# A four-layer gated cross-attention kernel: softmax maxima moved into spare rows of the key and query stacks in two layers, and GpSimd's early work reordered

## What was changed

GpSimd zeroes the stacks before it sends the constant rows of the first layer, and those wait for the context to land; the constant rows of the other layers wait for the first batch's scores. There are five stack slots instead of four. In every layer GpSimd issues the query stacks of batches 1 and 3 and SyncE those of batches 0 and 2. In layers three and four (L = 2 and 3, `NEAR`) the second matmul of `shifted` is gone: the maxima's halves are written by four DMAs a batch into rows 7 and 11 of each block of the query stack, beside key-stack rows that hold the constant; `shifted` and what follows it run four steps later there (`later`). Some semaphores are merged. The diff, cut:

```diff
+SLOTS = 5
+FIRST = (1, 3)
+NEAR = (2, 3)
+def later(L):
+    return 4 if L in NEAR else 0
...
+        def stack_queries(queue, L, b, landed):
+            c, i = divmod(b, BC)
+            cols = slice(P * i, P * (i + 1))
+            q, slot = qscr[c].rearrange("p (g t) -> p g t", g=NG)[:, :, cols], b % SLOTS
+            for j in range(4):
+                rows = slice(32 * j, 32 * (j + 1))
+                queue.dma_start(SQ[rows, slot, j, :].rearrange("p (g t) -> p g t", g=NG), q[rows]).then_inc(landed, 16)
...
-                load(L, 0, "q")
+                for b in (0, 2):
+                    stack_queries(sp, L, b, stack_in[b % SLOTS])
...
-                    sp.wait_ge(st_done, units0 + 4 * (b - BC + 1))
+                    if b >= SLOTS:
+                        sp.wait_ge(st_done, units0 + 4 * (b - SLOTS + 1))
...
+            def first_stacks(L):
+                seen, job = UNITS * L, query_job(L, 0)
+                if L > 0:
+                    pool.wait_ge(pv_done, seen)
+                for j in (job, job - 1):
+                    pool.wait_ge(p_put[j % 2], 48 * (j // 2 + 1))
+                pool.wait_ge(zeroed, ZEROED[L])
+                for b in FIRST:
+                    stack_queries(pool, L, b, first_in[b // 2])
...
-            order(pool.memset(ID[:], 0.0))
+            pool.memset(ID[:], 0.0)
+            pool.memset(NHL[:], 0.0)
+            order(pool.memset(SELW[:].rearrange("p h t -> p (h t)").bitcast(F32), 0.0))
+            zero_stacks()
+            pool.dma_start(SEL[:], a["select"]).then_inc(ld_sel, 16)
+            pool.wait_ge(ld_ctx, 16)
+            constant_rows(kscr[0:NC], "k_const", NC, scr_init)
+            constant_rows(qscr, "q_const", NC, scr_init)
...
-            constant_rows(kscr[NC:NL * NC], "k_const", (NL - 1) * NC, scr_rest)
...
+            first_stacks(0)
...
+            pool.wait_ge(s_done, 4)
+            constant_rows(kscr[NC:NL * NC], "k_const", (NL - 1) * NC, scr_rest)
...
+            def maxima_rows(L):
+                for b in range(NB):
+                    seen = NB * L + b
+                    pool.wait_ge(nm_lo, seen + 1)
+                    for j in range(4):
+                        if b >= 2:
+                            pool.wait_ge(st_done, UNITS * L + 4 * (b - 2) + j + 1)
+                        pool.dma_start(SQ[32 * j + 7:32 * j + 12:4, b % SLOTS, j, :], NMR[8 * j:8 * (j + 1), b % 4, :]
+                                       ).then_inc(max_in[j][b % 2], 16)
...
-                    if j == 0:
+                    if L in NEAR:
+                        pe.wait_ge(max_in[j][b % 2], 16 * (NB // 2 * NEAR.index(L) + b // 2 + 1))
+                    elif j == 0:
                         pe.wait_ge(nm_lo, batches0 + b + 1)
...
-                        pe.matmul(dst[:, cols], SK[:, slot, cols], SQ[:, slot, j, cols], start=L != 2, stop=False)
-                        mm = pe.matmul(dst[:, cols], SELW[:, NG * j + g, :],
-                                       NHL[:, b % 2, :], start=False, stop=True)
+                        mm = pe.matmul(dst[:, cols], SK[:, slot, cols], SQ[:, slot, j, cols], start=L != 2, stop=L in NEAR)
+                        if L not in NEAR:
+                            mm = pe.matmul(dst[:, cols], SELW[:, NG * j + g, :],
+                                           NHL[:, b % 2, :], start=False, stop=True)
...
-                for n in range(STEPS):
+                for n in range(STEPS + wait):
...
-                    if 0 <= n - ST_LAG < UNITS:
-                        shifted(n - ST_LAG)
+                    if 0 <= n - ST_LAG - wait < UNITS:
+                        shifted(n - ST_LAG - wait)
...
+                if L in NEAR and j == 3:
+                    order(ins)
+                    both = NM2[:, b % 2, :].rearrange("p (j r g) -> p j r g", j=4, r=2)
+                    ins = dve.tensor_copy(both[:, :, 1, :], both[:, :, 0, :])
```

More of the change, by code:

```diff
@@ L139, in due, with stacked @@
     return b if off == 0 and 0 <= b < NB else None
+SLOTS = 5
[3 more added lines that the diff above has]
+    return 4 if L in NEAR else 0
+def stacked(L, b):
+    slot = b % SLOTS
+    per_layer = len(range(slot, NB, SLOTS))
+    return 80 * (L * per_layer + b // SLOTS + 1) - 64 * (L + 1) * (slot in FIRST)
 def earlier(L):
@@ L184, in flamingo @@
         VA = VAF[:, 0:VA_N].rearrange("p (h d) -> p h d", d=DK + 1)
-        SK = sb("SK", [P, 4, CT], F16)
-        SQ = sb("SQ", [P, 4, 4, CT], F16)
+        SK = sb("SK", [P, SLOTS, CT], F16)
+        SQ = sb("SQ", [P, SLOTS, 4, CT], F16)
+        NMR = sb("NMR", [2 * NH, 4, P], F16)
+        LOWC = sb("LOWC", [2 * NH, 1])
+        NMZ = sb("NMZ", [2 * NH, 4, P], F16)
         XN = SQ[:].rearrange("p s j t -> p (s j t)").bitcast(F32)[:, 0:NB * P].rearrange("p (b d) -> p b d", b=NB)
@@ L208, in flamingo @@
         NM = sb("NM", [P, 2, NH])
+        NM2 = sb("NM2", [P, 2, 2 * NH])
         NHL = sb("NHL", [P, 2, P], F16)
@@ L296, in flamingo @@
         mscr = nc.dram_tensor("mscr", (2, NC, CT), F16, kind="Internal").ap()
-        ld_w, ld_ctx, ld_x, ld_small, ld_wo, ld_l2 = (
-            sem(n) for n in ("ld_w", "ld_ctx", "ld_x", "ld_small", "ld_wo", "ld_l2"))
+        ld_w, ld_ctx, ld_x, ld_small, ld_l2 = (
+            sem(n) for n in ("ld_w", "ld_ctx", "ld_x", "ld_small", "ld_l2"))
         ld_moe = sems("ld_moe", 6)
-        ld_mask, ld_fc, ld_rhs, ld_sel = sem("ld_mask"), sem("ld_fc"), sem("ld_rhs"), sem("ld_sel")
+        ld_mask, ld_fc, ld_sel = sem("ld_mask"), sem("ld_fc"), sem("ld_sel")
         scr_init, mask_put, mask_rows = sem("scr_init"), sem("mask_put"), sem("mask_rows")
@@ L314, in flamingo @@
         v_mm, v_out, v_ones = sem("v_mm"), sem("v_out"), sem("v_ones")
-        xn_ready, xt_mm, xt_hi, xt_lo = (sems(n, 9) for n in ("xn_ready", "xt_mm", "xt_hi", "xt_lo"))
-        stack_in, zeroed = sems("stack_in", 4), sem("zeroed")
+        xn_ready = sems("xn_ready", 9)
+        xt_mm, xt_hi, xt_lo = ({i: sem(f"{n}{i}") for i in used} for n, used in (
+            ("xt_mm", (0, 1, 2, 4, 5, 6, 7, 8)), ("xt_hi", (0, 1, 2, 4, 6, 7)), ("xt_lo", (0, 1, 2, 4, 5, 6, 8))))
+        stack_in, zeroed = sems("stack_in", SLOTS), sem("zeroed")
+        low_rows, big_rows = sem("low_rows"), sem("big_rows")
+        first_in = sems("first_in", 2)
+        max_in = [sems(f"max_in{j}_", 2) for j in range(4)]
         s_done, max_done, nt_done, nm_hi, nm_lo = (
@@ L383, in _, with stack_keys @@
             put_keys(0, 0)
-            def load(L, b, sides="kq"):
+            def stack_keys(L, b):
                 c, i = divmod(b, BC)
                 cols = slice(P * i, P * (i + 1))
[L389 to L395, removed]
+                k, slot = kscr[L * NC + c].rearrange("p (g t) -> p g t", g=NG)[:, :, cols], b % SLOTS
+                sp.dma_start(SK[:, slot, :].rearrange("p (g t) -> p g t", g=NG), k).then_inc(stack_in[slot], 16)
             for L in range(NL):
@@ L400, in _ @@
                     sp.wait_ge(mask_rows, 16 * 2 * NC)
+                    sp.wait_ge(big_rows, 32)
                 if L > 0:
@@ L408, in _ @@
                 for b in range(BC):
-                    load(L, b, "k")
+                    stack_keys(L, b)
                 put_queries(L, 0)
@@ L412, in _ @@
                 sp.wait_ge(zeroed, ZEROED[L])
-                load(L, 0, "q")
+                for b in (0, 2):
+                    stack_queries(sp, L, b, stack_in[b % SLOTS])
                 if L == 0:
-                    load(L, 1, "q")
                     put_keys(0, 1)
-                    for b in range(2, BC):
-                        load(L, b, "q")
                     load_experts(0)
-                    put_queries(L, 1)
+                put_queries(L, 1)
+                if L == 0:
                     load_experts(1)
[L422 to L425, removed]
                 for b in range(BC, NB):
@@ L433, in _ @@
                         put_keys(L + 1, chunk_at(K_PUTS[L], b))
-                    sp.wait_ge(st_done, units0 + 4 * (b - BC + 1))
+                    if b >= SLOTS:
+                        sp.wait_ge(st_done, units0 + 4 * (b - SLOTS + 1))
                     if i == 0:
                         wait_written(stack_job(0, c) if L == 0 else query_job(L, c))
-                    load(L, b)
+                    stack_keys(L, b)
+                    stack_queries(sp, L, b, stack_in[b % SLOTS])
                     if L == 0 and b < 2 * BC:
@@ L490, in _ @@
             pool.memset(VA[:, :, DK:DK + 1], 1.0).then_inc(v_ones, 1)
+            pool.wait_ge(ld_sel, 16)
+            pool.tensor_copy(SELW[0:LO_AT + NH, :, :], SEL[:].rearrange("p (h o) -> p h o", o=1).to_broadcast((LO_AT + NH, NH, P))
+                             ).then_inc(sel_wide, 1)
+            first_stacks(0)
+            pool.dma_start(MKI[:], a["mask1"]).then_inc(ld_mask, 16)
+            pool.dma_start(MK8W[:], a["mask3"]).then_inc(ld_mask, 16)
+            pool.wait_ge(s_done, 4)
```

(86 more changed lines are left out.)

44 lines of the change are left out of this document (17 added, 27 removed).

## What the kernel has to compute

```python
for L in range(4):
    q, k, v = proj(layernorm(x)), proj(ctx), proj(ctx)          # 16 heads of 8
    s = einsum('bhqd,bhkd->bhqk', q, k) / sqrt(8)
    s = where(mask_L, s, -inf)                                   # layers 2, 3, 4
    x = x + tanh(g_xattn[L]) * (softmax(s) @ v) @ Wo
    x = x + tanh(g_ffn[L]) * ffn_L(layernorm(x))
# ffn: 9 GELU experts; int8 MLP; 16-bit fixed-point gated MLP; int8 product
```

## Where the time went without the edit

| what | value |
|---|---|
| time before, median of 3 (lowest to highest) | 913.9 us (913.82 to 915.3) |
| profiled execution: its own time, its span | 913.97 us, 912.2 us |
| TensorE matmul busy | 698.0 us (77%), 9148 matmuls |
| VectorE busy | 700.8 us (77%) |
| ScalarE busy | 521.4 us (57%) |
| GpSimd busy | 115.4 us (13%) |
| matmuls that add the maxima, all layers | 1024, 154.9 us busy, 222 ns each |
| largest TensorE share of the chain that ended last | 55%; VectorE 26% |

### One profiled run, no edit

One profiled execution on the slowest core, in us unless ns is written; L12 is line 12 of the kernel. 1 busy time (PEld: TensorE's weight loads), 2 busy tenths in 40 slices (PEclk: granted clock), 3 DMA queues, 4 the chain that ended last, 5 costly groups with the idle time before them and its releaser, 6 DMA issues.

```text
span 912.2 us, 23228 instructions
## 1 busy us (share of the span) xinstructions
PE 698.0 (77%) x9148; PEld 547.8 (60%) x9148; DVE 700.8 (77%) x1816; ACT 521.4 (57%) x931; POOL 115.4 (13%) x108
## 2 busy tenths in 40 slices
PE   0288898699999999789877838999959006599971
PEld 0166677467777777677764717888844005478751
DVE  6888876787797979887886756666577988677758
ACT  0445686799999999466545423555527212266541
POOL 4331185100000000114600000000010400000000
PEclk9999999899999999999998879999979557699995
DMA  6446330100000000143301001222010000222201
GB/s 226 141 145 202 88 94 14 24 2 1 2 2 20 7 23 15 31 119 100 79 18 24 1 22 49 72 72 78 20 24 0 1 0 0 58 66 66 49 2 46
DMA packets 90109, 45.68 MB, mean 50 GB/s; under 512 B 73033, under 2 KB 87538, under 8 KB 89618
## 3 DMA queue, kind: packets, MB, share of 16 engines
q1 hardware_dynamic: 88482, 39.27, 15.7%
q0 software_dynamic: 1520, 4.94, 1.7%
HBM read 30.53 MB, written 16.39 MB: 51 GB/s over the span
## 4 chain that ended last, share of the span: by engine, by line
PE 55%; DVE 26%; issue 8%; ACT 4%; DMA 3%; SPq 2%; POOL 0%; DVEq 0%; ACTq 0%; POOLq 0%
PE bank L573 7%; PE bank L575 7%; PE bank L574 7%; PE bank L705 6%; PE bank L626 5%; PE bank L692 5%; PE bank L693 5%; DVE NM L1443 3%; PE bank L750 3%; PE bank L946 2%; PE bank L927 2%; PE bank L724 2%; PE bank L625 2%; SPq L395 1%; PE bank L691 1%
## 5 line engine op out<-in xcount | busy, mean ns | idle before, releaser
L1109 ACT ACTIVATE PR<-bank 128x512 f32<-128x512 f32 x256 | 151.4, 592 | 151.9 <-PE bank L693 150.6
L1443 DVE TENSOR_REDUCE NM<-bank 128x4 f32<-128x512 f32 x256 | 173.2, 680 | 43.2 <-PE bank L626 41.9
L692 PE MATMUL bank<-SQ,SK 128*128 128x128 f16 x1024 | 155.1, 222 | 0.2 <-ACT PR L1109 0.2
L693 PE MATMUL bank<-NHL,SELW 128*128 128x128 f16 x1024 | 154.9, 222 | 0.0
L626 PE MATMUL bank<-SK,SQ 128*128 128x128 f16 x1024 | 114.3, 227 | 29.9 <-DMA SQ<-qscr 15.6
L133 DVE SCALAR_TENSOR_TENSOR REGION<-REGION,HS 128x512 f16<-128x512 f32 x144 | 104.3, 762 | 27.9 <-ACT REGION L1138 27.2
L626 PEld LDWEIGHTS bank<-SK,SQ 128*128 128x128 f16 x1024 | 82.1, 102 | 51.1 <-DVE NM L1443 17.3
L1131 ACT ACTIVATE REGION<-bank,EXPERTS 128x512 f32<-128x512 f32 x144 | 108.3, 779 | 6.1 <-PE bank L575 5.3
L573 PE MATMUL bank<-REGION 128*128 128x128 f16 x576 | 99.8, 221 | 4.3 <-DVE REGION L133 3.9
L692 PEld LDWEIGHTS bank<-SQ,SK 128*128 128x128 f16 x1024 | 101.6, 99 | 1.6 <-ACT PR L1109 1.2
L693 PEld LDWEIGHTS bank<-NHL,SELW 128*128 128x128 f16 x1024 | 101.5, 99 | 0.2
(11 more groups left out here) (289 smaller groups left out, 1467.6 us busy)
## 6 DMA issues: line engine op xcount, KB each, us to landing
SK<-kscr SPq DMA_DIRECT2D x64, 128.0 KB, 2.6
SQ<-qscr SPq DMA_DIRECT2D x256, 32.0 KB, 2.2
kscr<-PJH SPq DMA_DIRECT2D x32, 128.0 KB, 2.1
qscr<-PJH SPq DMA_DIRECT2D x32, 128.0 KB, 2.1
REGION<-up_w_in SPq DMA_DIRECT2D x3, 768.0 KB, 5.3
REGION<-down_w_in SPq DMA_DIRECT2D x3, 768.0 KB, 5.3
kscr<-PJL SPq DMA_DIRECT2D x16, 128.0 KB, 2.1
qscr<-PJL SPq DMA_DIRECT2D x16, 128.0 KB, 2.1
```

Of the source, the lines that this page charges most:

```text
L692: pe.matmul(dst[:, cols], SK[:, slot, cols], SQ[:, slot, j, cols], start=L != 2, stop=False)
L693: mm = pe.matmul(dst[:, cols], SELW[:, NG * j + g, :], NHL[:, b % 2, :], start=False, stop=True)
L1109: act.activation(PR[:, m % 4, :], bank[2 + m % 2][:], ACT.Exp, scale=float(DK) ** -0.5).then_inc(exp_done, 1)
L1443: dve.tensor_reduce(NM[:, b % 2, 4 * j:4 * j + 4], bank[n % 2][:].rearrange("p (g t) -> p g t", g=NG), AX.X, ALU.max, negate=True).then_in ...
```

## A guess before measuring

TensorE was taken to set the pace in layers three and four. Gains of 15 + 11 - 6 + 3 + 3 = 26 us gave 888 us, taken as 890, between 877 and 905, with chance 0.88 of faster.

## On the chip

Run time went down by 2.4%.

The changed kernel takes 892.83 us (median of 4 runs, 891.96 to 894.63) beside 914.44 us for the kernel before (4 runs): ratio 0.9759, 95% interval 0.9734 to 0.9784. The prediction was 890 us, with a range of 877 to 905.

A forecast was written before the change was run, and what follows sets the result against it.

The forecast's parts named there:

- The worth of the matmuls: Layers three and four: 256 matmuls, 15.0 us of TensorE time removed in each; 15 us back in three, 11 in four.
- TensorE's share in the middle of a layer: TensorE busy 80.00 of 80 us mid layer three, 70.2 of 75 us in layer four; taken to set the pace.
- VectorE's share, rising towards 0.86: Layer four: with matmuls gone, VectorE's share rises towards 0.86 and some TensorE savings turn into waits; 11 us counted.
- The charge for the lag: Layers three and four: pipelines four steps longer, four score-only units at head, four exponential-only at end; 3 us a layer.
- the fourth row landing 4.7 us after the maxima are split: GpSimd's DMAs of maxima: 0.585 us per issue, 2.3 us landing; six units of over 1 us each keep them off the path.
- the way to a slower kernel: GpSimd's four DMAs at 1.75 us each pace 32 batches at 7 us, not about 6; near 940 us; slower chance 0.08.
- The start: Context load (8.87 us) and first query stack (6.59 us) stop sharing DMA engines with constant rows; 3 us counted.
- The second issuing queue: Start of each later layer: two queues issue the first stacks; 1 us each, 3 us in the sum.

## Review

### Why the prediction was right, and which of its terms were not

**The time and the direction were right**: 892.83 us measured for 890 forecast, from 914.44. The main cause is the one named, the 512 matmuls taken out of layers three and four. The kernel before with these matmuls left out and nothing in their place took 896.16 us, ratio 0.9807 to the kernel before; the changed kernel with them put back took 911.53, ratio 0.9969, against 0.9759 without them, some 19 us. The second cause is GpSimd's zeroing placed first: alone it gave 908.89 us beside 916.27, ratio 0.9913.

**The worth of the matmuls was put too high.** The prediction counted 256 matmuls of 58.5 ns, 15.0 us, in full in layer three and 11 us in layer four, less 3 us a layer for the lag: 12 and 8 us. The traces show 8.7 and 6.8 us, with some 2 us of scatter between profiles (a run whose attention was that of the kernel before took 119.8 and 107.6 us in these layers, where the kernel before has 117.8 and 105.2). What failed is the step from TensorE's share in the middle of a layer to all 64 units.
- In layer three the forecast nearly holds in the middle, between the first exponential and the last score, where all parts of a unit's work run side by side. The kernel before takes 97.0 us there for 55 steps, the same kernel without the matmuls 86.5; the changed kernel with them put back takes 88.4 us for 51 steps, without them 78.7. Both pairs give 0.19 of the 0.234 us a step that four matmuls cost. The units at the head and the tail are paced by other things, and theirs are not won: the matmuls taken out of the old pipeline alone gave 10.5 us in the layer's middle and 9.6 in the whole layer.
- In layer four the step goes from 1.35 to 1.25 us (74.5 us for 55 steps, 63.6 for 51), under half of what was removed; like for like the matmuls gave 0.08 us a step in the old pipeline (69.9 us for 55) and 0.14 in the new one (70.5 us for 51 with them). Two waits of TensorE grew there. One is a round trip in each batch that does not shrink: TensorE transposes the maxima, ScalarE and VectorE read them, and the next transpose into the same bank waits for that. TensorE's listed waits for it rose from 3.4 to 6.0 us in the layer. The other is for the query stacks' loads, 0.4 us before and 2.4 after in the layer's middle. The prediction put the loss down to VectorE's share, rising towards 0.86; VectorE was busy for 45.3 of 60 us there, 0.75 after 0.70 before. A run that made the round trip 0.26 us a batch longer had TensorE's wait for it at 8.7 us for 6.0 and layer four at 101.4 us for 98.4, 3.0 of the 4.2 us that 16 batches add, so it seems to be on the path. That rests on one profile of each kernel; the times' intervals overlap. What the loads' wait is worth is not shown.

**The charge for the lag held, as far as it can be measured.** 6 us were charged for both layers. The changed kernel with the matmuls put back, ratio 0.9969, has the old kernel's matmuls with lag, DMAs and five slots; the old kernel with its zeroing first, ratio 0.9913, has none of these. That is some 5 us, give or take 2.5. By stretches of single profiles it is 2.4 and 2.7 us, no more than the scatter between profiles.

**The DMAs stayed off the path, thanks to the lag.** The prediction had the fourth row landing 4.7 us after the maxima are split, with six units of over 1 us each before its first use, and named as the way to a slower kernel that four of them pace a batch. (Its 940 us for that doesn't follow from its own figures: 32 batches at 1 us more each, added to 890, are some 922.) Four issues take 4 x 0.545 = 2.2 us in a batch of about 5, and landing took 2.0 us. Without the lag TensorE waited 15.6 us for them in layer four and the kernel took 910.67 us: at that lag most of the gain is gone.

**The start was mis-sized, and mostly for another reason.** The prediction gave it 3 us, for constant rows that no longer share the DMA engines with the context and the first query stack. For the context this was wrong: in the kernel before, GpSimd issued the first layer's rows at 13.77 and 14.30 us, when the context had landed at 10.52, and the context load took 8.42 to 8.87 us in the four kernels with the old order of the rows and 8.36 to 8.43 in the four with the new one. For the first query stack it was right: its loads landed in 2.1 us (median) for 6.7, and in 6.4 when only the zeroing was moved and the rows stayed beside them. But little of that came through: the first scores began 10.8 us earlier, and VectorE, busy with other work, took the first maximum 7.7 us earlier, only 1.3 us more than with the zeroing alone.

The main part of the start is VectorE: a copy of ten columns took 5.12 us because it stood until GpSimd's zeroing of the stacks ended, at 21.6 us, and 0.17 us when the zeroing ran at 2.1 to 6.5 us. With the zeroing moved alone the first maximum came 6.4 us earlier. A run of the old kernel in which GpSimd only waited for VectorE's scales shows that it is the overlap: the copy took 0.17 us, a later operation of 0.17 us took 3.15 and ended with the zeroing again, and the time was 913.44 us, ratio 0.9986. The 5.12 us stood in the trace of the kernel before, on the chain, and was passed over.

**The second issuing queue won nothing that shows.** 1 us was counted for the start of each of layers two to four. The lead of 7.7 us at the first maximum is 7.5 us at layer two's first score (373.0 to 365.5) and 7.6 at layer three's: batch 0, which the first score needs, is still issued by SyncE. A gain of under 2 us would not stand out from the scatter between profiles.

Sum of the terms: 26 us forecast, 22.4 us between the spans; too much for the matmuls and the queue, too little for the start. So the closeness of 890 to 892.83 is in part luck: these errors offset each other.

### What to carry to other kernels

An instruction that takes thirty times its usual time on the chain (5.12 us for ten columns) is worth a look at what the other engines did at its end: here GpSimd's bulk zeroing held VectorE, and it belongs where VectorE waits for data anyway. Price a removed matmul by the steps that TensorE paces, not by all of them; where a pipeline has a round trip between engines that a shorter step does not shrink, or loads that come no sooner, less of it comes back. A DMA in the middle of a software pipeline is free only with a lag that covers issue and landing, and the lag has its own price: with the DMAs and the fifth slot some 5 us for two layers here. A load that lands 4 us sooner wins only what the next engine in line is free to take, here 1.3 us at most.

### What was not expected of the hardware

VectorE operations of 0.17 us stood for up to 5 us, until GpSimd's zeroing was over, in both places where they met it. GpSimd's first affine select came after 9.5 to 11.1 us in which the profile shows no work of it (11.10 us in the kernel before, 9.61 in the changed one), whatever stood ahead of it; no run here shows what it does in that time.
